# Norms, expert products, combination and a top-64 search of a two-layer transformer, reordered

## What was changed

- The context work (norm and transposes) runs in the block that loads x, and waits for its own transfer.
- One stage replaces the first norm and the norm of latents: the second norm's scale is worked out from the first's variance, ScalarE writes the twice-scaled rows, and the transposes take these. The weights of the cross projection are loaded during it.
- Experts: the weights of the hidden product become the stationary operand, so its result comes out turned; VectorE copies the slot's two 128x1024 halves of the weights to a fixed place first. The transposes of the hidden rows and their copies are gone. The taps of the filter are made in eight of the slots.
- The combination adds to x, and the norm that followed is done in it, batch by batch. The norm stage behind it is gone.
- Second attention, tiles of 344 keys and more: the row's two halves are first replaced by their elementwise maximum and minimum; the 64 largest of the one and the 32 largest of the other are found, and the 64th of both follows from these.

```diff
--- before.py
+++ after.py
@@ -407,10 +392,10 @@
 PC = DC // 2
 
...
         with nc.Block() as block:
             @block.sync
             def _(sp):
-                sp.dma_start(raw[:], d["ctx_768"].rearrange("b c d -> c b d")).then_inc(loaded, 16)
+                sp.dma_start(raw[:], d["ctx_768"].rearrange("b c d -> c b d")).then_inc(context_in, 16)
+                sp.dma_start(G.ident[:], d["c_ident"]).then_inc(context_in, 16)
+                for b in range(B):
+                    sp.dma_start(G.x[:, b * NT:(b + 1) * NT, :],
+                                 d["x"][b].rearrange("(t p) d -> p t d", p=P)).then_inc(loaded, 16)
                 with nc.allow_non_contiguous_dma(reason="a gain's features onto partitions"):
-                    sp.dma_start(gb[:, 0, :], d["L0_xattn_ln_x_g"].rearrange("(k p) -> p k", p=PC)).then_inc(loaded, 16)
-                    sp.dma_start(gb[:, 1, :], d["L0_xattn_ln_x_b"].rearrange("(k p) -> p k", p=PC)).then_inc(loaded, 16)
+                    sp.dma_start(gb[:, 0, :], d["L0_xattn_ln_x_g"].rearrange("(k p) -> p k", p=PC)).then_inc(gains_in, 16)
+                    sp.dma_start(gb[:, 1, :], d["L0_xattn_ln_x_b"].rearrange("(k p) -> p k", p=PC)).then_inc(gains_in, 16)
+                sp.wait_ge(loaded, 16 * B)
 
             @block.vector
             def _(dve):
                 step = chain(dve, dve_steps)
-                dve.wait_ge(loaded, 48)
+                dve.wait_ge(context_in, 32)
...
+class CrossWeights:
...
+def norm_twice(nc, G, W, tag, gain):
...
+                W.load(nc, sp)
+
+            @block.vector
+            def _(dve):
+                step = chain(dve, dve_steps)
+                for t in range(0, TT, NT):
+                    dve.tensor_tensor(G.x[:, t:t + NT, :], G.x[:, t:t + NT, :], G.branch[:, t:t + NT, :], ALU.add
+                                      ).then_inc(summed, 1)
+                for t in range(TT):
+                    if t % NT == 0:
+                        dve.wait_ge(summed, t // NT + 1)
+                    ins = dve.bn_stats(stats[:, t, :], G.x[:, t, :])
+                step(ins)
+                for t in range(TT):
+                    ins = dve.bn_aggr(mv[:, t, :], stats[:, t, :])
+                step(ins)
+                first, second = rstd[:, 0, :], rstd[:, 1, :]
+                step(dve.tensor_scalar(first, mv[:, :, 1], EPS, None, ALU.add))
+                step(dve.reciprocal(second, first))
+                step(dve.tensor_tensor(second, second, mv[:, :, 1], ALU.mult))
+                dve.tensor_scalar(second, second, EPS, None, ALU.add).then_inc(moments_ready, 1)
+                dve.wait_ge(rooted, 1)
+                step(dve.reciprocal(rstd[:], root[:]))
+                for t in range(TT):
+                    dve.tensor_scalar(G.x[:, t, :], G.x[:, t, :], mv[:, t, 0:1], rstd[:, 0, t:t + 1],
+                                      ALU.subtract, ALU.mult).then_inc(x_ready, 1)
+
+            @block.scalar
+            def _(act):
+                def evacuate(b):
+                    for k in range(KD):
+                        n = b * KD + k
+                        act.wait_ge(turned, n + 1)
+                        act.activation(G.xT[:, k, b * S:(b + 1) * S], pT[n % 2][:].rearrange("p a b -> p (a b)"),
+                                       ACT.Identity, bias=gb[:, 1, k:k + 1], scale=gb[:, 0, k:k + 1]).then_inc(copied, 1)
+
+                act.wait_ge(moments_ready, 1)
+                act.activation(root[:], rstd[:], ACT.Sqrt).then_inc(rooted, 1)
+                act.wait_ge(loaded, 32)
+                for b in range(B):
+                    for t in range(b * NT, (b + 1) * NT):
+                        act.wait_ge(x_ready, t + 1)
+                        act.activation(G.branch[:, t, :], G.x[:, t, :], ACT.Identity, scale=rstd[:, 1, t:t + 1]
+                                       ).then_inc(hatted, 1)
+                    if b >= 1:
+                        evacuate(b - 1)
+                evacuate(B - 1)
+
+            @block.tensor
+            def _(pe):
+                for n in range(B * KD):
+                    b, k = n // KD, n % KD
+                    pe.wait_ge(hatted, (b + 1) * NT)
+                    if n >= 2:
+                        pe.wait_ge(copied, n - 1)
+                    for q in range(NT):
+                        ins = pe.transpose(pT[n % 2][:, q, :], G.branch[:, b * NT + q, k * P:(k + 1) * P], G.ident[:])
+                    ins.then_inc(turned, 1)
...
@@ l0_experts
-        h = [flat[:, i * F0:(i + 1) * F0] for i in range(2)]
-        hT = [flat[:, (2 + i) * F0:(3 + i) * F0].rearrange("p (f q) -> p f q", f=FT) for i in range(2)]
+        hT = [flat[:, i * F0:(i + 1) * F0] for i in range(2)]
+        first = [flat[:, (2 + i) * F0:(3 + i) * F0].rearrange("p (k f) -> p k f", k=KD) for i in range(2)]
         px = ps("px", [P, KD, P])
         ph = [ps(f"ph{i}", [P, 512]) for i in range(2)]
-        pT = [ps(f"pT{i}", [P, HF, P]) for i in range(2)]
...
                 def hidden(j):
-                    e = pe.value_load(R.expert[0:1, j:j + 1], min_val=0, max_val=E0 - 1)
                     pe.wait_ge(x_ready, j + 1)
                     for half in range(2):
                         if j >= 1:
                             pe.wait_ge(h_done, 2 * (j - 1) + half + 1)
-                        for k in range(KD):
-                            w = R.w1[:, bass.ds(e, 1), k, half * 512:half * 512 + 512].rearrange("p a f -> p (a f)")
-                            ins = pe.matmul(ph[half][:], xsT[:, j % 2, k, :], w, start=(k == 0), stop=(k == KD - 1))
+                        pe.wait_ge(w1_brought, 2 * j + half + 1)
+                        for f in range(HF):
+                            for k in range(KD):
+                                ins = pe.matmul(ph[half][:, f * P:(f + 1) * P], first[half][:, k, f * P:(f + 1) * P], xsT[:, j % 2, k, :],
+                                                start=(k == 0), stop=(k == KD - 1))
                         ins.then_inc(h_full, 1)
-
-                def turn_hidden(j):
-                    for half in range(2):
-                        pe.wait_ge(h_done, 2 * j + half + 1)
-                        if j >= 1:
-                            pe.wait_ge(hT_ready, 2 * (j - 1) + half + 1)
-                        for f in range(HF):
-                            at = (half * HF + f) * P
-                            ins = pe.transpose(pT[half][:, f, :], h[j % 2][:, at:at + P], G.ident[:])
-                        ins.then_inc(h_turned, 1)
 
                 def out(j):
                     pe.wait_ge(w2_loaded[j % 2], 16 * (j // 2 + 1))
@@ -1353,21 +1412,30 @@
                         pe.wait_ge(y_done, j - 1)
                     for f in range(FT):
                         if f % HF == 0:
-                            pe.wait_ge(hT_ready, 2 * j + f // HF + 1)
-                        ins = pe.matmul(py[j % 2][:], hT[j % 2][:, f, :], w2[:, j % 2, f, :],
+                            pe.wait_ge(h_done, 2 * j + f // HF + 1)
...
+                def taps(c):
+                    pe.wait_ge(K.dve_steps, made + K.STEPS * (c + 1))
+                    if c >= 1:
+                        pe.wait_ge(taps_read, c)
+                    for i in range(CW):
+                        ins = pe.matmul(pk[:, i, :], K.V[:, CW * c + i, :], K.U[:, CW * c + i, :], start=True, stop=True)
+                    ins.then_inc(tapped, 1)
 
                 turn_rows(0)
                 turn_rows(1)
                 hidden(0)
                 for j in range(SLOTS):
-                    turn_hidden(j)
                     if j + 1 < SLOTS:
                         hidden(j + 1)
-                    out(j)
                     if j + 2 < SLOTS:
                         turn_rows(j + 2)
+                    out(j)
+                    if j % K.PIECES == 1 and 1 <= j // K.PIECES <= CHUNKS:
+                        taps(j // K.PIECES - 1)
...
             @block.vector
             def _(dve):
+                def bring(j):
+                    e = dve.value_load(R.expert[0:1, j:j + 1], min_val=0, max_val=E0 - 1)
+                    for half in range(2):
+                        if j >= 1:
+                            dve.wait_ge(h_full, 2 * (j - 1) + half + 1)
+                        w = R.w1[:, bass.ds(e, 1), :, half * 512:half * 512 + 512].rearrange("p a k f -> p (a k) f")
+                        dve.tensor_copy(first[half], w).then_inc(w1_brought, 1)
+
+                dve.wait_ge(R.w1_loaded, 16 * E0)
+                bring(0)
                 for j in range(SLOTS):
-                    if j >= 2:
-                        dve.wait_ge(y_full, j - 1)
-                    for half in range(2):
-                        dve.wait_ge(h_turned, 2 * j + half + 1)
-                        dve.tensor_copy(hT[j % 2][:, half * HF:half * HF + HF, :], pT[half][:]).then_inc(hT_ready, 1)
-                    if j // K.PIECES < CHUNKS:
-                        K.piece(dve, j // K.PIECES, j % K.PIECES)
```

(179 more changed lines are left out.)

131 lines of the change are left out of this document (43 added, 88 removed).

## The computation

```python
x = layernorm(x + L0_attn(x))                      # no gain
x = layernorm(x + L0_xattn(ctx, x))                # ln = layernorm(x)*g + b; xn = layernorm(ctx)*g + b
#   q = ln @ Wq.T; kv = concat([xn @ Wkv.T, ln @ Wlkv.T]); rmsnorm on q and k; softmax; @ Wo.T
x = layernorm(x + L0_ffn(x))                       # top 2 of 8 experts: relu(x @ W1) @ W2, F = 1024
x = layernorm(x + L1_attn(x))                      # 16 heads, causal, 16 memory keys + 512 keys
#   dots mixed over heads; vk = 64th largest of each row; dots below vk are masked; softmax; mixed again
x = layernorm(x + L1_xattn(x, ctx))                # its S4D filter (taps, then spectrum) depends on weights alone
x = layernorm(x + L1_ffn(x))
```

## The kernel as it stood

| | us |
|---|---|
| time, median of 3 (range) | 3644.81 (3632.73 to 3649.38) |
| profiled execution, its span | 3649.2, 3647.4 |
| load of x ends, first copy of the next stage | 10.5 |
| first norm with its transposes | 302.7 to 323.2 |
| context stage | 323.5 to 332.8 |
| norm of latents | 333.1 to 350.2 |
| one expert slot, start to start (866.60 to 874.58) | 7.98 |
| indirect gathers of the combination, first issue to last landing | 1026.6 to 1068.2 |
| following norm, last TensorE transposes | 1096.7 |
| window 1250 to 2580 (second attention): span, PE, DVE, POOL busy | 1330.0, 925.63, 1278.14, 636.41 |
| window 740 to 1060 (experts, taps): span, PE, DVE busy, granted clock | 320.0, 315.46, 152.16, 0.95 |
| busy over the span: PE, DVE, ACT, POOL | 2816.1, 2401.5, 1113.6, 978.2 |

### One profiled run, no edit

How to read it: one execution, slowest core, us unless ns; L and a number is a source line. 1 busy time by engine, 2 the same in 40 slices (tenths; PEclk the granted TensorE clock), 3 DMA queues, 4 the chain that set the end, 5 groups by cost and what they waited for, 6 DMA issues and landing times. The chain is left out here.

```text
span 3647.4 us, 41333 instructions
## 1 busy us (share of the span) xinstructions
PE 2816.1 (77%) x12008; PEld 1875.4 (51%) x12008; DVE 2401.5 (66%) x7594; ACT 1113.6 (31%) x2881; POOL 978.2 (27%) x1242
## 2 busy tenths in 40 slices
PE   4754997299977767875787577755469989999999
PEld 2322564176764345644554455444346656666666
DVE  4995564455340999899989998999856525212112
ACT  1111563044313333433343334332232123222121
POOL 2551000300030445444544454545412210000000
PEclk7555997599976778687868787866679999999999
DMA  2000000455533211221122112111020041212212
GB/s 92 0 0 16 6 1 20 171 159 169 163 110 102 85 56 53 75 71 59 54 75 70 60 54 73 60 60 36 5 79 1 1 99 59 74 52 70 71 52 68
DMA packets 180764, 235.39 MB, mean 65 GB/s; under 512 B 35761, under 2 KB 138869, under 8 KB 180286
## 3 DMA queue, kind: packets, MB, share of 16 engines
q1 hardware_dynamic: 177470, 224.37, 19.1%
q0 software_dynamic: 3072, 8.39, 0.7%
HBM read 170.57 MB, written 62.13 MB: 64 GB/s over the span
## 5 line engine op out<-in xcount | busy, mean ns | idle before, releaser
L2063 DVE MATCH_REPLACE8 a_rest<-a_best,a_rest 128x416 f32<-128x416 f32 (+54 forms) x1308 | 603.0, 468 | 0.0
L2071 DVE MAX8 a_best<-a_rest 128x8 f32<-128x416 f32 (+54 forms) x1308 | 564.3, 472 | 0.0
L1746 PE MATMUL a_pat<-a_kp,a_probs 128*128 128x128 f32 x1344 | 292.9, 392 | 205.5 <-POOL a_kp L1965 200.3
L1746 PEld LDWEIGHTS a_pat<-a_kp,a_probs 128*128 128x128 f32 x1344 | 260.5, 289 | 286.6 <-POOL a_kp L1965 263.4
L2004 POOL TENSOR_SCALAR a_probs<-a_mixed,a_best 128x120 f32<-128x120 f32 (+12 forms) x208 | 285.7, 1373 | 334.7 <-DVE a_best L2075 304.1
L1727 PE MATMUL a_psc<-a_kT,branch 64*128 64x264 f32 (+3 forms) x640 | 226.5, 613 | 165.9 <-ACT a_stage L1829 165.2
L3131 DVE TENSOR_TENSOR tl_hT<-tl_act_out,tl_gate 128x512 f32<-128x512 f32 x128 | 88.6, 692 | 385.8 <-ACT tl_act_out L2999 385.7
L1727 PEld LDWEIGHTS a_psc<-a_kT,branch 64*128 64x128 f32 x640 | 119.3, 263 | 255.0 <-ACT a_stage L1829 230.1
L1737 PE MATMUL a_pmix<-a_rows,a_kpre 128*128 128x264 f32 (+41 forms) x528 | 181.5, 472 | 84.3 <-ACT a_mixed L1862 79.8
L2913 PE MATMUL tl_py<-tl_w,tl_hT 128*128 128x256 f32 x1024 | 241.6, 379 | 0.0
L2894 PE MATMUL tl_ph<-xT,tl_w 128*128 128x512 f32 x512 | 240.7, 592 | 0.0
(11 more groups left out here) (418 smaller groups left out, 5295.9 us busy)
## 6 DMA issues: line engine op xcount, KB each, us to landing
f_w<-in_L_ffn_W SPq DMA_DIRECT2D x39, 1024.0 KB, 5.6
tl_gate<-l_gates SPq DMA_DIRECT2D x256, 128.0 KB, 2.9
l_scores<-a_stage SPq DMA_DIRECT2D x32, 528.0 KB, 2.7
l_scores<-a_stage SPq DMA_DIRECT2D x32, 400.0 KB, 2.4
l_scores<-a_stage SPq DMA_DIRECT2D x32, 272.0 KB, 2.1
f0o_w<-in_L_ffn_W SPq DMA_DIRECT2D x8, 1024.0 KB, 12.6
sorted_x<-z_blank SPq DMA_DIRECT2D x1, 4992.0 KB, 15.6
f_xs<-sorted_x SPq DMA_DIRECT2D x39, 128.0 KB, 5.2
```

What stands on the lines that cost most here:

```text
L1746: ins = pe.matmul(pat[:, at + c, :], probs[:, g % 4, c * P:(c + 1) * P], kp[:, g % 4, :], start=True, stop=True)
L2063: last[a] = signal(dve.match_replace(rest[:, a, 0:wd], best[:, a, q - 1, :], rows_of[a] if q == 1 else rest[:, a, 0:wd], GONE))
L2071: last[a] = signal(dve.max(best[:, a, q, :], rest[:, a, 0:wd]))
```

## A guess before measuring

The span was taken as a row of stages, each bound by its own engine, so gains add: -28 - 34 + 27 - 20 - 33 = -88 us, from 3644.8 to 3557 us, between 3535 and 3592.

## Measured

Faster: a run takes 1.5% less time than it did.

| | before | after |
|---|---|---|
| time, median (range), us | 3638.77 (3629.46 to 3649.38) | 3583.99 (3579.28 to 3586.06) |
| ratio after to before, 95% interval | | 0.9846 (0.9818 to 0.9874) |
| span of the profiled execution, us | 3647.4 | 3582.3 |

What follows compares the result with a forecast made beforehand.

Steps and rivals of the forecast that it cites:

- The sum: Whole kernel: -28 - 34 + 27 - 20 - 33 = -88 us, from 3644.8 to 3557 us.
- Norms and cross attention, forecast -28: Front of the kernel: one set of statistics starts the cross projection near 327, saving 31 us; longer load costs about 3.
- Experts, forecast -34: Expert slots on TensorE: eight transposes (0.88 us) go, hidden product stays 3.6 us; 39 x 0.87 = -34 us.
- The feared rival: Experts: 128-column products wait for weight loads or VectorE's copy, 0.19 us a pass, +101 us, ending at 3658; slower: chance 0.03.
- Taps, forecast +27: Filter taps (27.1 us), hidden under the 40 us gather before, now lie on the experts' TensorE-bound path: +27 us.
- Combination, forecast -20: End of the combination: norm work done per batch behind the gather takes about 20 us off that stage.
- Search, forecast -33: Second attention, VectorE-bound: halving saves 0.7 us at width 528, 0.1 at 344; -38 over 96 tiles, less some 5: -33.

## Review

### Why the prediction was right within its range, and wrong in one step

**The main cause.** The change gains 55 us (3638.8 to 3584.0) in two places. Merging the first norm with the norm of the latents, making the context while x loads and loading the cross weights early is worth 21 to 26 us: with these alone put back the kernel took 3605.3 us, and its profiled span grew by 25.7. The new order of the experts and the combination with its norm is worth 31 us: with these alone put back it took 3614.8 us. The halved search, the third part, is worth nothing that can be measured: with whole-row searches and all else changed the kernel took 3581.6 us.

**The sum.** Forecast were 88 us, from 3644.8 to 3557, within 3535 to 3592; 55 came. The missing 33 us are nearly all the search's 33, the one step whose gain did not come. The other terms were each within 10 us, and two misses in the experts, one each way, partly cancelled. That the time still fell inside the range, 8 us from its upper end, is owed to the range's width and in part to that cancelling.

**Norms and cross attention, forecast -28: right in mechanism, slightly too large.** The forecast took one set of statistics for two norms and let the cross projection start near 327 us instead of 358.4, three later for the longer load. It starts at 332.7 us. The first attention, which the change doesn't touch, ended at 305.4 us instead of 301.4, of which 2.2 us come from the load (with the old load put back it ended at 303.2, so the rest is spread). Add, statistics and scaling took 13.2 us up to ScalarE's first scaling, where 12 were forecast, and ScalarE's 16 scalings and 8 evictions 12.7 us (319.6 to 332.4).

**Experts, forecast -34: size off by 5 us.** It was argued that the hidden product keeps its columns when the weights become stationary, and so its time, and that only the eight transposes go. A slot fell from 7.98 to 7.24 us, 0.74 instead of 0.87, and 39 slots make 29 us: the hidden product did get longer, as its 32 passes of 128 columns took 3.57 us, where 8 of 512 columns had taken 3.43 us start to start. The feared rival, passes at the pace of their weight loads (0.19 us), didn't occur, and VectorE's copies of the weights (0.69 us a half) were hidden behind TensorE's second product.

**Taps, forecast +27: too large by 10 us.** The products that sum the filter's taps moved from the combination, where the gather hid them, into the experts, where TensorE sets the pace. Their 27.1 us were taken over from the combination as if they were the work's own. They were its time at a granted clock of 0.51. In the experts' stretch, at 1.00, the same 512 passes take 17 us; and in the trace of before the first 15 passes, run before the clock fell, came every 32 ns, the others every 53. Both errors together: the stretch of the experts lost 13.3 us, where -7 was forecast.

**Combination, forecast -20: right.** With the norm done batch by batch behind the gather, -17.8 us; the gather still ends it, and one batch is left behind the last landing.

**Search, forecast -33: this step failed.** The forecast said that halving saves 0.7 us a tile at 528 keys and 0.1 at 344, 38 us over 96 tiles, less some 5 for dependent short operations. The wide groups moved by -4.5 us in all, and the end of the kernel not at all. VectorE did pace them: what two runs below took out of its work there came off the kernel's time, 10 us in each. The price of the searches and removals was right: with the two costs below removed, the pair of 520 and 528 keys takes 17.9 us instead of the 19.2 of whole rows, 1.3 less, where some 1.4 were forecast. What was wrong is the price of what halving adds. First, the pairwise maximum and minimum were priced as if VectorE were alone; they are issued just when the search before them has released GpSimd's comparison against the 64th value, and in 38 of 48 pairs of tiles the third of the four takes up to twice its time (0.83 us instead of 0.42 at 264 columns). With the comparison held back alone the kernel took 3574.0 us, 10 less than the changed kernel's 3584.0. Second, a wait for the search just issued costs 0.22 us in each pair; without it alone the kernel took 3573.8 us, 10 less. Third, the four small instructions of the tail cost 0.57 us in 40 of the 48 pairs, where the forecast had some 0.4 by its own figures (0.3 within the 0.95 us it added to each tile, 0.1 of the 5 us for dependent short operations). With the first two gone together the kernel took 3559.3 us, 22 less than with whole-row searches, so they make 25 of the 29 to 33 us missing. That the rest, some 4 to 8 us, is the tail was argued from its durations and not shown; no run removed it.

Two places of the Trainium skill bear on these. SBUF — State Buffer, section "SBUF: two separate sides", says that a VectorE instruction with two SBUF inputs and a GpSimd instruction that reads SBUF exclude each other, whichever starts first holding the ports for its whole length. The traces agree that they collide (both get longer, 0.42 to 0.83 us and 1.98 to 2.50 us) and that single-input searches beside GpSimd don't (0.42 us); but the measurement differs in extent, as VectorE lost 0.41 us, and the second and the fourth instruction ran at full pace while the comparison was still under way. Why it is the third is open. VectorE: DVE Perf Modes, section "The DRAIN you can't avoid", says that in a row of eight copies a semaphore after each cost nothing extra. No trace here speaks against that for the signal alone: each search gives one, and the next starts 0.33 us after it. But where the engine also waits for the search just issued, 0.56 us passed to the next instruction.

What stays open: why the groups of 24 to 144 keys differ by several us between executions, also of the same search (43.5 and 40.3 us for the group that starts the second batch, both with whole rows). VectorE waits there for ScalarE, 74 to 82 us in all, and what sets ScalarE's time wasn't tried. These differences, and 3.3 us more of this waiting with halving than without, cover the 4.5 us that halving does save in the wide groups.

### What to carry to other kernels

Before a long instruction is split into short ones, price the joints in the place where they will stand: what the other engines start at that moment, and whether the program waits for an instruction that it has only just issued; here 25 us hung on two such joints, and without them halving was worth 22 us instead of nothing. A duration read from a stretch at half the granted clock is not the duration of the work elsewhere: here small products were cheaper beside dense ones, where the 27 us of the taps were 17. Work moved under a gather comes off but for its last batch: from the gather's last landing to the end of the norm's transposes passed 28.5 us before and 9.3 after.

### What the runs showed of the hardware

- TensorE: the same 512 passes, each 16 columns with 32 columns of weights of its own, took 27.1 us at a granted clock of 0.51 and 17 us at 1.00; start to start a pass took 53 ns at 0.50 and 32 at 1.00, within one trace too, so doubling the clock did not halve it.
- TensorE: 32 passes of 128 columns, each with its own weights, took 3.57 us, 8 of 512 columns 3.43 us, start to start.
- VectorE and GpSimd: in 38 of 48 pairs one of four elementwise instructions of two SBUF inputs (0.42 us at 264 columns) took up to twice its time (0.83 us) beside GpSimd's comparison, and the comparison went from 1.98 to 2.50 us at 504 columns; MAX8 and MATCH_REPLACE8 beside it kept their 0.42 us.
- VectorE: a wait for the search just issued (264 columns and less) added 0.22 to 0.23 us to the next instruction's start, in each of 48 pairs.
